# Keys made transposed and placed by DMAs ahead of the first queries, in a gated cross-attention layer

**Profile.** One profiled execution on the slowest core, in us unless ns is written; L12 is line 12 of the kernel. 1 busy time (PEld: TensorE's weight loads), 2 busy tenths in 40 slices (PEclk: granted clock), 3 DMA queues, 4 the chain that ended last, 5 costly groups with the idle time before them and its releaser, 6 DMA issues.

```text
span 549.9 us, 7957 instructions
## 1 busy us (share of the span) xinstructions
PE 497.6 (90%) x3096; PEld 363.0 (66%) x3096; DVE 398.6 (72%) x921; ACT 207.9 (38%) x337; POOL 67.6 (12%) x115
## 2 busy tenths in 40 slices
PE   2588946999999999999999999999999999999897
PEld 1355435845977387845977397745977397748786
DVE  6757475859879497959978497959888496935633
ACT  4143611472225612473225612463135612370230
POOL 4336002020110102020110102020101000020100
PEclk9955976999999999999999999999999999999999
DMA  8361140012302140112202140113202040100001
GB/s 289 102 197 41 39 112 6 2 51 75 83 1 77 41 119 0 41 51 87 71 1 77 41 118 1 41 51 103 56 1 79 2 118 2 45 35 1 0 39 38
DMA packets 13472, 32.08 MB, mean 58 GB/s; under 512 B 1748, under 2 KB 2588, under 8 KB 13308
## 3 DMA queue, kind: packets, MB, share of 16 engines
q1 hardware_dynamic: 7127, 14.86, 9.5%
q10 hardware_dynamic: 6309, 16.73, 9.4%
HBM read 14.28 MB, written 4.19 MB: 34 GB/s over the span
## 4 chain that ended last, share of the span: by engine, by line
PE 73%; DVE 21%; issue 2%; ACT 2%; DMA 1%; POOL 0%; DVEq 0%; ACTq 0%
PE psF L1177 16%; PE psF L1129 13%; PE psX L1160 7%; PE psX L1062 5%; DVE max_t L772 4%; PE psO L1256 4%; PE psX L1233 4%; PE psX L1045 3%; PE psF L1248 2%; PE psO L1248 2%; DVE probs L697 2%; PE psF L1135 2%; PE psX L1228 2%; PE psX L1101 2%; PE psF L1008 2%
## 5 line engine op out<-in xcount | busy, mean ns | idle before, releaser
L772 DVE TENSOR_REDUCE max_t<-psX 128x4 fp32r<-128x616 f32 x128 | 99.1, 794 | 7.9 <-PE psX L1160 6.2
L1177 PE MATMUL psF<-w_hi,h_hi 128*128 128x284 f32 (+1 forms) x240 | 72.5, 302 | 0.0
L1177 PE MATMUL psF<-w_lo,h_hi 128*128 128x284 f32 (+1 forms) x240 | 70.3, 293 | 0.0
L1177 PE MATMUL psF<-w_hi,h_lo 128*128 128x284 f32 (+1 forms) x240 | 70.2, 292 | 0.0
L558 ACT ACTIVATE probs<-psX 128x1024 f32<-128x1024 f32 x64 | 64.2, 1026 | 14.6 <-PE psX L1233 14.6
L1160 PE MATMUL psX<-km,qT 128*128 128x308 f32 x256 | 64.7, 342 | 5.3 <-DVE max_t L772 3.9
L1160 PEld LDWEIGHTS psX<-km,qT 128*128 128x128 f32 x256 | 48.3, 206 | 20.0 <-DVE max_t L772 9.7
L474 ACT ACTIVATE h_hi<-psF 128x512 fp32r<-128x512 f32 x59 | 34.4, 594 | 54.4 <-PE psF L1135 54.4
L1177 PEld LDWEIGHTS psF<-w_hi,h_hi 128*128 128x128 f32 x240 | 45.2, 188 | 4.8 <-issue 4.7
L1129 PE MATMUL psF<-xT_lo,w_hi 128*128 128x512 f32 x118 | 45.6, 400 | 0.0
L1177 PEld LDWEIGHTS psF<-w_hi,h_lo 128*128 128x128 f32 x240 | 45.2, 189 | 0.0
(11 more groups left out here) (176 smaller groups left out, 924.7 us busy)
## 6 DMA issues: line engine op xcount, KB each, us to landing
qT<-probs SPq DMA_DIRECT2D x32, 256.0 KB
qT<-probs ACTq DMA_DIRECT2D x16, 256.0 KB
x<-in_x_dram ACTq DMA_DIRECT2D x8, 512.0 KB, 3.3
x_ln<-in_x_dram ACTq DMA_DIRECT2D x7, 512.0 KB, 3.3
out_dram<-x ACTq DMA_DIRECT2D x7, 512.0 KB, 2.7
turn<-in_turns_dram SPq DMA_DIRECT2D x2, 512.0 KB, 7.6
heads_t<-in_w_dram SPq DMA_DIRECT2D x1, 1024.0 KB, 8.7
heads_t<-in_w_dram SPq DMA_DIRECT2D x1, 994.0 KB, 8.5
```

The lines of the kernel that those rows point to most:

```text
L772: V.tensor_reduce(max_t[:, k, half, :].rearrange("p (h g) -> p g h", h=2)[:, 2 * j:2 * j + 2, :], psX[:, 2 * j:2 * j + 2, 0:2 * S].rearran ...
L1177: ins = mm(out_bank(d, k)[:, cs], a[:, m, tokens(k)], w[:, m, cs], start=m == 0 and i == 0, stop=m == HT - 1 and i == 2)
```

**Starting point.**

| what | before |
|---|---|
| time, median of 3 | 552.54 us |
| the profiled execution's own time | 552.04 us |
| its span | 549.9 us |
| TensorE matmul busy | 497.6 us (90%) |
| VectorE busy | 398.6 us (72%) |
| ScalarE, GpSimd busy | 207.9 us, 67.6 us |
| TensorE busy in 204:272, 272:340 and 340:410 us | 66.0 of 68, 65.1 of 68, 67.8 of 70 us |
| granted TensorE clock in 0:25, 25:50, 50:90, 90:140, 140:204 us | 1.00, 0.51, 0.80, 0.96, 1.00 |
| TensorE busy in 0:25, 25:50 and 50:90 us | 10.1 of 25, 18.4 of 25, 27.4 of 40 us |
| LayerNorm statistics amid the first maxima, from 41.03 us | 1.40 us, and 0.4 us to gather them |

**Task.**

```python
# B=4, T=1024, E=256, S=154 keys, H=16 heads of D=16, HID=1024, 3 experts of rank 8
q = (layernorm(x) @ Wq.T + bq) * D**-0.5
k = ctx @ Wk.T + bk
v = ctx @ Wv.T + bv
k = xpos(k, downscale=True)      # per head: pairs (x1, x2) turned by an angle and scaled by position
q = xpos(q, downscale=False)
attn = softmax(q @ k.T) @ v      # per head
x = x + tanh(g_xattn) * (attn @ Wo.T + bo)
h = relu(mole(layernorm(x), W1)) # mole: x W + b + routed mixture of three LoRA experts
x = x + tanh(g_ffn) * mole(h, W2)
```

**Change tried.** The key projection has weights and context swapped, so that its result has features on partitions, in the order of the queries' features. VectorE turns the keys there by the operations of the queries (`key_products`, `key_turn`), ScalarE and VectorE split them (`k_hi`, `k_lo`), and twelve DMAs place the rows in `km` and twelve more in `kr`, whose blocks lie elsewhere. The key transposes, the masks and `ks` are gone. The constant rows of `km` and `kr` are copied once by ScalarE; the memsets of `kr`, `v_sb` and `vr_sb` are on GpSimd. The first keys are made ahead of the first queries, with their weights loaded ahead of the others. The LayerNorm statistics of chunk 1 come ahead of the first maxima, and the first load for them is issued earlier. The queries of chunk 1 are projected behind the last values of chunk 0, into other banks, and their products come behind the heads' work. The diff is cut to its core.

```diff
...
         km = sb("km", [P, NG, 2, S], F32R)
-        kr = sb("kr", [P, 2, 5 * P], F32R)
+        kr = sb("kr", [P, NG * (P + 32) + 96], F32R)
...
         vr_sb = sb("vr_sb", [P, NQ, P])
-        ks = sb("ks", [P, 2, NG, P], F32R)
+        k_c, k_s = sb("k_c", [P, 2, S]), sb("k_s", [P, 2, S])
+        k_hi, k_lo = sb("k_hi", [P, 2, S], F32R), sb("k_lo", [P, 2, S], F32R)
...
-        ctx_sb, k_rc, k_ev, k_rs = x_ln[:, 0:2, :], x_ln[:, 0:2, :], x_ln[:, 2:4, :], xn[:, 0:2, :]
+        ctx_sb = x_ln[:, 0:2, :]
...
             return psF[:, g // 2, :] if g % 2 else psO[:, :]
+        def key_bank(b):
+            return (psF[:, 2, 0:2 * S] if b else psO[:, 0:2 * S]).rearrange("p (a s) -> p a s", a=2)
+        def q_bank(c, s):
+            return psX[:, s + 2 if c == 1 else s, :]
...
+        def key_parts(terms):
+            return [(t, s, hh) for t in terms for s in range(2) for hh in range(2)]
+        def key_src(t, s, hh):
+            return (k_lo if t == 2 else k_hi)[HR * hh:HR * hh + HR, s, :].bitcast(F32)
+        def km_dst(t, s, hh):
+            return km[HR * hh + 2 * t + s:HR * hh + HR:8, :, hh, :].bitcast(F32)
+        def rest_blocks(rows, hh):
+            o = 96 * hh
+            return kr[rows, o:o + NG * (P + 32)].rearrange("p (g z) -> p g z", z=P + 32)[:, :, 0:SR]
+        def kr_dst(t, s, hh):
+            return rest_blocks(slice(HR * hh + 2 * t + s, HR * hh + HR, 8), hh).bitcast(F32)
...
+            sp.dma_start(wkv_sb[:, :, :], wkv.rearrange("(f p) n -> p f n", p=P)).then_inc(wkv_loaded.sem, 16)
+            sp.dma_start(tab[:, :], tables).then_inc(tab_loaded.sem, 16)
...
             sp.dma_start(turn[:, 0], turns[0]).then_inc(turn_loaded.sem, 16)
-            sp.dma_start(tab[:, :], tables).then_inc(tab_loaded.sem, 16)
-            sp.dma_start(ctx_0[:, 0, :], ctx_in[0, 0:P]).then_inc(ctx_loaded.sem, 16)
-            sp.dma_start(ctx_0[0:SR, 1, :], ctx_in[0, P:S]).then_inc(ctx_loaded.sem, 16)
             stage("w1", w1)
-            sp.dma_start(wkv_sb[:, :, :], wkv.rearrange("(f p) n -> p f n", p=P)).then_inc(wkv_loaded.sem, 16)
...
+            def rows_of_keys(b):
+                if b:
+                    sp.wait_ge(sc_ps.sem, sc_ps.at(2 * b - 1))
+                else:
+                    sp.wait_ge(km_init.sem, 2)
+                for t, s, hh in key_parts((0, 2)):
+                    done = k_low_s if t == 2 else k_high_s
+                    sp.wait_ge(done.sem, done.at(b))
+                    sp.dma_start(km_dst(t, s, hh), key_src(t, s, hh)).then_inc(k_rows.sem, 16)
+            def rows_of_rest_keys(b):
+                if b == 0:
+                    sp.wait_ge(kr_init.sem, 2)
+                for t, s, hh in key_parts(range(3)):
+                    sp.dma_start(kr_dst(t, s, hh), key_src(t, s, hh)[:, P:S]).then_inc(kr_rows.sem, 16)
...
             sp.dma_start(turn[:, 1], turns[1]).then_inc(turn_loaded.sem, 16)
+            rows_of_rest_keys(0)
...
             for c in range(1, B * UB):
+                if c % 2 == 0:
+                    rows_of_keys(c // 2)
                 rows_of_queries(c)
+                if c % 2 == 0:
+                    rows_of_rest_keys(c // 2)
...
+            nc.gpsimd.memset(kr[:, :].bitcast(F32), 0.0).then_inc(kr_zero.sem, 1)
+            nc.gpsimd.memset(v_sb[:, :, :], 0.0)
+            nc.gpsimd.memset(vr_sb[:, :, :], 0.0).then_inc(v_zero.sem, 1)
...
                     rstd(1, ln2_agg, ln2_eps, ln2_rstd, c - 1)
+                if not last:
+                    rstd(0, ln1_agg, ln1_eps, ln1_rstd, c + 1)
...
                         pool.wait_ge(w_lo[n].sem, 1)
-                if not last:
-                    rstd(0, ln1_agg, ln1_eps, ln1_rstd, c + 1)
-                if first:
...
-            def key_operands(b):
...
+            def key_constants():
+                act.wait_ge(const_p.sem, 2)
+                one = [ident_0[:, HR * hh + KM:HR * hh + KM + 1].unsqueeze(2) for hh in range(2)]
...
+                    copy(km[:, :, hh, :], one[hh].to_broadcast([P, NG, S])).then_inc(km_init.sem, 1)
+                act.wait_ge(kr_zero.sem, 1)
+                for hh in range(2):
+                    rows = slice(HR * hh, HR * hh + HR)
+                    copy(rest_blocks(rows, hh), one[hh][rows].to_broadcast([HR, NG, SR])).then_inc(kr_init.sem, 1)
+            def key_high(b):
+                act.wait_ge(k_rot.sem, k_rot.at(b))
+                copy(k_hi[:, :, :], k_c[:, :, :]).then_inc(k_high_s.sem, 1)
+            def rows_of_keys(b):
+                if b:
+                    act.wait_ge(sc_ps.sem, sc_ps.at(2 * b - 1))
+                act.wait_ge(km_init.sem, 2)
+                act.wait_ge(k_high_s.sem, k_high_s.at(b))
+                for t, s, hh in key_parts((1,)):
+                    act.dma_start(km_dst(t, s, hh), key_src(t, s, hh)).then_inc(k_rows.sem, 16)
...
                         ctx_copy(b + 1)
+                if u == 1 and not last:
+                    key_high(b + 1)
                 heads_high(c, 0)
+                if u == 1 and not last:
+                    rows_of_keys(b + 1)
...
+            act.dma_start(ctx_0[:, 0, :], ctx_in[0, 0:P]).then_inc(ctx_loaded.sem, 16)
+            act.dma_start(ctx_0[0:SR, 1, :], ctx_in[0, P:S]).then_inc(ctx_loaded.sem, 16)
+            key_constants()
+            ctx_copy(0)
+            normalise(0, x_ln, 0, ln1_rstd, ln1_out, None)
+            load(0, 1, 1)
             stage_high("wq")
-            normalise(0, x_ln, 0, ln1_rstd, ln1_out, None)
+            key_high(0)
...
             nc.scalar.activation(gate[:, :], g_b, ACT.Tanh).then_inc(gate_ready.sem, 1)
-            ctx_copy(0)
+            rows_of_keys(0)
...
-            def keys_bias(b):
...
+            def key_products(b):
+                if b == 0:
+                    dve.wait_ge(tab_loaded.sem, 16)
...
-            def rotate_keys(b):
...
-            def key_operands(b):
...
+                for s in range(2):
+                    for dst, w in ((k_c, s), (k_s, 1 - s)):
+                        V.scalar_tensor_tensor(out=dst[:, w, :], in0=key_bank(b)[:, s, :], scalar=bk_c[:, s:s + 1],
+                                               in1=turn_k[:, w ^ s, :], op0=ALU.add, op1=ALU.mult).then_inc(k_prod.sem, 1)
+            def key_turn(b):
+                dve.wait_ge(k_prod.sem, k_prod.at(b))
+                for s, op in enumerate((ALU.subtract, ALU.add)):
+                    V.tensor_tensor(k_c[:, s, :], k_c[:, s, :], k_s[:, s, :], op).then_inc(k_rot.sem, 1)
+            def key_low(b):
+                dve.wait_ge(k_high_s.sem, k_high_s.at(b))
+                V.tensor_tensor(k_lo[:, :, :], k_c[:, :, :], k_hi[:, :, :].bitcast(F32), ALU.subtract).then_inc(k_low_s.sem, 1)
...
                     if second:
+                        head_low(d, 1)
+                        q_products(c, u)
                         q_turn(c)
-                        head_low(d, 1)
-                        q_low(c)
...
                         q_low(c, (1,))
+                if u == 0:
+                    values_bias(b)
                 if first:
-                    key_operands(b)
-                    values_bias(b)
-                elif u == 0:
-                    values_bias(b)
-                    key_operands(b)
+                    ln1_stats(c + 1)
...
                     ln2_stats(d, 1 - u)
+                if second:
+                    q_low(c)
...
                 if u == 1 and not last:
-                    keys_bias(b + 1)
-                    rotate_keys(b + 1)
+                    key_products(b + 1)
+                    key_turn(b + 1)
                 head_low(c, 0)
-                if not last:
+                if u == 1 and not last:
+                    key_low(b + 1)
+                if not last and not first:
...
             ln1_stats(0)
-            V.memset(ks[:, :, :, :].bitcast(F32), 0.0).then_inc(const_v.sem, 1)
-            V.memset(kr[:, :, :].bitcast(F32), 0.0).then_inc(const_v.sem, 1)
-            V.memset(v_sb[:, :, :], 0.0).then_inc(const_v.sem, 1)
-            V.memset(vr_sb[:, :, :], 0.0).then_inc(const_v.sem, 1)
-            dve.wait_ge(w_hi["wq"].sem, 1)
-            V.tensor_tensor(**low_args("wq")).then_inc(w_lo["wq"].sem, 1)
-            xT_split(0)
-            dve.wait_ge(const_v.sem, 5)
-            V.memset(ks[:, :, :, :].rearrange("p a g (h r) -> p (a g h) r", h=2)[:, :, KM:KM + 1].bitcast(F32), 1.0)
+            dve.wait_ge(v_zero.sem, 1)
...
             ins.then_inc(const_v.sem, 1)
+            key_products(0)
+            key_turn(0)
+            key_low(0)
+            dve.wait_ge(w_hi["wq"].sem, 1)
+            V.tensor_tensor(**low_args("wq")).then_inc(w_lo["wq"].sem, 1)
+            xT_split(0)
...
                         for f in range(FT):
-                            ins = mm(psX[:, s, :], w[:, f, P * s:P * s + P], a[:, f, :], start=n == 0, stop=n == 5)
+                            ins = mm(q_bank(c, s), w[:, f, P * s:P * s + P], a[:, f, :], start=n == 0, stop=n == 5)
...
```

(124 more changed lines are left out.)

**Outcome.** Change in run time: -2.6%.

The changed kernel takes 538.63 us (median of 4 runs, 536.79 to 540.27) where the kernel before takes 552.97 us (552.28 to 556.73): the ratio is 0.9738 with a 95% interval of 0.9698 to 0.9777, 14.3 us less. The profiled execution took 536.79 us, with a span of 535.0 us.

A forecast was written before the change was run, and what follows sets the result against it. The prediction took TensorE to bound the kernel in the steady steps. It summed 8.4 + 7.5 + 4 + 2 = 22 us saved, shaded by 1 us, to 531.5 us, with 525 to 539 us in 8 of 10 cases.

The forecast's parts named there:

- Steady steps: Steps that begin the three later batches: 2.8 us less each on TensorE, 8.4 us in all.
- The transposes and their wait: TensorE in each later batch: key transposes go, 0.44 us idle ahead and 1.62 us until the next tile, 2.0 us saved.
- the columns: Key projection of each later batch: streams 154 columns where it streamed 256, perhaps 0.8 us less.
- the DMAs that place the key rows would hide: Later batches: placing DMAs have some 15 us before the first score needs them, and should hide.
- First scores: Start: with keys made earlier, the query rows' landing decides; about 29 us in place of 35.03, 6 us saved.
- Statistics out of the first maxima: Start: statistics that interrupt the maxima move into the wait ahead of the first scores, 1.5 us more saved.
- Heads of chunk 0 ahead of the second queries: Second step: output projection waits 5.48 us for heads; with queries behind heads and last values it starts about 4 us earlier.
- A clock that holds through the shorter pause: Second step: output projection runs at about half clock; a shorter pause may hold it, perhaps 2 us to the next hidden layer.
- The risk named for slower: Key rows land late, TensorE waits some 5 us in each later batch, crowded start gains nothing: about 559 us; slower 0.03.

**Why the prediction was right in direction and in the steady steps, and too large at the start.**

The main cause of the gain is time taken out of TensorE's own queue in the three later batches. Each step that begins a batch takes 60.9 us where it took 63.8. That is 8.6 us of the 14.9 us between the two profiled spans (14.3 us between the medians). Unused transposes put back alone made it 62.45 us; with the columns of the old key projection as well it was 63.34 us. The rest is as long as the 0.44 us that TensorE had waited for VectorE ahead of the transposes, a wait that no run put back. The other part is the start: 7.7 us up to the rest scores of chunk 1. At the end 1.6 us are lost.

- Steady steps, forecast 8.4 us: measured 8.6 us. The transposes and their wait were put at 2.0 us a batch and the columns at 0.8; with 1.5 + 0.44 and 0.9 us both were about right. That the DMAs that place the key rows would hide was right too: no wait for them stands in these steps.
- First scores, forecast 6 us, at about 29 us: measured 2.8 us, at 32.26. This is the step that failed most. The forecast had rightly named the query rows as what would decide, and mis-sized their landing: in the kernel before the last rows are issued by 26.67 us, and 29 us leaves 2.3 us behind that, while in the changed kernel they are issued by 27.08 us and the scores follow 5.2 us later. The bytes take that time. Nearly nothing moves until 24 us (39 GB/s from 22 to 24 us). From 24 to 32 us the DMAs move some 270 GB/s with all 16 engines busy, and 1.6 MB of that are the rows. The first row is issued at 22.41 us and the scores follow 9.85 us later. Cutting 0.49 MB of rows shortened that by 1.6 us, and holding back the weight loads issued at 27 us by 0.9 us. The trace of the kernel before has the same stretch, 268 GB/s from 24 to 31 us with all engines busy, so the landing could have been sized from it. With the keys made behind the queries the scores started at 35.08 us, where the kernel before has 35.03: the early keys are worth 2.8 us, and what lies ahead of that is the rows' own way.
- Statistics out of the first maxima, forecast 1.5 us: from first maxima to first rest scores it took 15.65 us and takes 14.19, 1.46 us less.
- Heads of chunk 0 ahead of the second queries, forecast 4 us at the output projection: measured 3.7 us (7.9 less 4.2). With the old order put back the 5.48 us wait returned, the rest scores of chunk 1 came 2.3 to 3.2 us later behind the second ones of chunk 0, and the kernel took 541.89 us. So up to there the new order is worth less than at the projection.
- A clock that holds through the shorter pause, forecast 2 us: it held in this trace and gave nothing, and it does not always hold. The output projection ran at a granted clock of 1.00 and took 3.1 us in place of 5.15 (67.73 to 70.83, before 75.66 to 80.81). But the transposes behind it started 10.44 us after it, against 10.35 before. In the kernel with unused transposes put back, which does the same work up to there behind the same short pause, the clock fell to half at 70 us and the projection took 4.61 us. The transposes started 10.69 us after it (69.42 to 80.11). So a projection at full clock is worth about 0.25 us here. Reading the timeline, of the 2.05 us by which the projection is shorter than before, VectorE kept 1.25: it does the query products and the turn first, so the residual starts at 71.47. GpSimd kept 0.78: its two small operations ahead of the power took 0.56 and 0.67 us while VectorE subtracted query parts from 74.64 us on, and before 0.20 and 0.23 us. In that pause the clock then fell after all, and it was at half from 73 to 86 us. With the old order put back GpSimd's two took 0.20 and 0.23 us again, and the transposes started 9.92 us behind a projection of 4.64 us (73.32 to 83.24). That the new order moves work into this stretch is shown by it; the shares of the two engines are read from the traces, as no run moved the residual ahead alone.
- The end, not in the forecast: from the rest scores of chunk 7, the last chunk, to the end of the span it took 61.7 us and takes 63.3. The granted clock is at half in 500 to 502 us, behind pauses of TensorE that both kernels have (1.14 and 0.98 us busy in the 2 us before), and the first hidden-layer matmuls at that place take 3.77 us where they took 2.75. No engine has more work there. With the unused transposes put back, which changes nothing in this stretch, the clock stayed at 1.00, these matmuls took 2.75 us (at 506.15 us) and the stretch 61.7 us, while the other variants took 63.2 to 63.5 us. So this is no fixed price of the change. Why the clock falls in some traces and not in others stays open.
- The risk named for slower, key rows that land late in the three later batches, did not occur: each of these steps became about 2.9 us shorter.

The sum with the measured terms is 8.6 + 2.8 + 1.5 + 3.7 + 0 - 0.2 - 1.6 = 14.8 us (the 0.2 is what the second step lost up to the rest scores of chunk 1), near the 14.9 us between the spans. These terms divide one pair of traces, so that they add up is no test of them. The total of 538.6 us lay in the range of 525 to 539 us, at its edge, 7 us above the predicted 531.5; a gain of 14.3 us stood where 21 were forecast. The parts that fell short are the first scores (3.2 us), the clock (2 us) and the loss at the end (1.6 us).

The windows near the end, kernel after (busy time of TensorE, its weight loads, VectorE, ScalarE and GpSimd, each with its instructions; granted clock; DMA share; GB/s):

```profile
498.00:500.00 2.00, 1.14 (x32) 0.90 (x32) 1.49 (x4) 0.32 (x1) 0.00 (x0) 0.89 0.00 0
500.00:502.00 2.00, 2.00 (x10) 1.60 (x7) 1.60 (x8) 0.21 (x1) 0.00 (x0) 0.50 0.03 8
502.00:504.00 2.00, 2.00 (x8) 1.63 (x7) 1.04 (x4) 0.00 (x0) 0.00 (x0) 0.76 0.00 0
```

and of the kernel before, at the same work:

```profile
514.00:516.00 2.00, 0.98 (x26) 0.87 (x30) 1.99 (x5) 0.38 (x1) 0.00 (x0) 1.00 0.00 0
516.00:518.00 2.00, 2.00 (x24) 1.58 (x17) 1.37 (x7) 0.21 (x1) 0.00 (x0) 1.00 0.00 0
```

**What to carry to other kernels.**

Where one engine is busy in nearly the whole span, cost a change by what leaves that engine's queue; here 2.9 us a batch was forecast to within 0.1 us, and unused work put back gave 2.4 us of it again, piece by piece. When a wait is removed, the next one has to be sized from when its data lands, not from when it is issued: bytes, the rate of just that kind of transfer, and what else is on the DMA engines. A gain ahead of a serial chain over several engines counts only once the chain itself starts earlier: look at what each engine does just before its turn. And where stretches with the same instructions differ by 1 to 2 us between traces, as here at the start and at the end, compare two kernels stretch by stretch before a difference of totals is put down to an edit.

**What the runs showed of the hardware.**

TensorE starts at half pace although the granted clock reads 1.00: two matmuls of 512 columns took 1.06 us in the first projection and 0.62 us once it was faster. The change of pace came at about 18.3 us in the changed kernel and at about 18.7 us in the one with unused key transposes put back. It came only behind the whole projection, after 20.3 us, in three others: with the old key columns put back as well, with 0.49 MB of query rows left out, and with the weight loads held until the rows had landed. Up to there all of them do the same. That moved the query rows by up to 1.2 us. What sets the moment was not found. These lines of the timeline are the changed kernel's:

```profile
17.66 0.91 PE L1096 MATMUL psX<-xT_hi,wq_hi 128*128 128x512 f32 x2
18.41 0.62 PE L1096 MATMUL psX<-xT_lo,wq_hi 128*128 128x512 f32 x2
```

and this one is of the kernel with the weight loads held:

```profile
19.60 1.06 PE L1097 MATMUL psX<-xT_hi,wq_lo 128*128 128x512 f32 x2
```

The granted clock also rises at different moments of the same work. It goes from 0.50 to 1.00 at about 49 us in the changed kernel and at about 53 us with the queries of chunk 1 back in their old place or with the transposes put back, and all three have done the same instructions up to there. From the first to the second rest scores it then takes 8.4 us or 10.1. The clock also fell at 70 us with the transposes put back and only at 73 us in the changed kernel, and near the end it fell in the one and not in the other. So 1 to 2 us between two traces can come from when the clock changes, and the changed kernel's own runs span 536.8 to 540.3 us; that the clock makes this spread was not shown. The granted share is 0.50 or 1.00 in every stretch without such a change. The Trainium skill, "TensorE: Matmul & The Clock Gate", section "What's actually happening", has these levels as 1.2 and 2.4 GHz and says that the same kernel shows a varying number of slow matmuls from run to run; these traces, of variants with the same instructions up to there, agree.

GpSimd operations on 128x4 elements took 0.56 and 0.67 us while VectorE ran a subtraction with both operands in SBUF. In the kernel before, where VectorE computed statistics beside them, they took 0.20 and 0.23 us:

```profile
83.53 0.20 POOL L328 TENSOR_TENSOR ln_v<-ln_m,eps 128x4 f32<-128x4 f32 x1 [30.89 <-DVE ln_m L618]
83.70 0.23 POOL L329 TENSOR_SCALAR ln_n<-ln_m 128x4 f32<-128x4 f32 x1
```

The Trainium skill, "SBUF — State Buffer", section "Who interferes with whom", states that a VectorE instruction with two SBUF inputs contends with a GpSimd instruction that reads SBUF; the trace agrees.

DMAs that place rows from SBUF to SBUF moved 272, 291 and 197 GB/s in three windows of 2 us with all 16 engines busy, while the weight loads were held back. In the changed kernel the weight loads from HBM, behind the rows, moved 374 and 413 GB/s in the microseconds from 32 to 34. These windows are of the kernel with the loads held (columns as in the windows near the end, above):

```profile
25.00:27.00 2.00, 0.00 (x0) 0.00 (x0) 1.88 (x8) 1.69 (x3) 0.00 (x0) 1.00 1.01 272
27.00:29.00 2.00, 0.00 (x0) 0.00 (x0) 0.85 (x7) 0.00 (x0) 0.88 (x3) 0.79 1.02 291
29.00:31.00 2.00, 0.00 (x0) 0.00 (x0) 0.00 (x0) 1.14 (x3) 1.92 (x3) 0.50 0.99 197
```
